# Unpacking a fourth NF4 unit inside the layers ahead of the NF4 part, with codes loaded in step and a new order of work

**Profiler page.** The page is one execution under the profiler, slowest core; times in us unless marked ns, Lnnn a source line. Parts: engine busy times, 40 slices in busy tenths (PEclk is TensorE's granted clock), DMA queues, the critical chain, the costliest instruction groups (busy, mean ns, idle before and its releaser), DMA issues.

```text
span 494.5 us, 4924 instructions; the slowest of 8 cores (463.5 to 494.5 us)
## 1 busy us (share of the span) xinstructions
PE 435.8 (88%) x1686; PEld 228.2 (46%) x1686; DVE 344.3 (70%) x495; ACT 295.1 (60%) x358; POOL 185.1 (37%) x125
## 2 busy tenths in 40 slices
PE   0224999987799999799999999999999999999995
PEld 0222645533345554345555554555535555555552
DVE  2889753777787984676896877875986999960000
ACT  0798069744545452566877876975877998840000
POOL 3300035398583752030443352443352455541000
PEclk9999999999799999788888888888889999999999
DMA  6999999955001030399569586794685899500000
GB/s 153 318 268 249 184 298 299 310 142 177 2 0 44 3 85 0 83 232 232 134 151 218 157 206 144 169 209 143 172 199 137 200 232 221 141 12 7 17 17 17
DMA packets 25737, 73.95 MB, mean 150 GB/s; under 512 B 4192, under 2 KB 7648, under 8 KB 25712
## 3 DMA queue, kind: packets, MB, share of 16 engines
q1 hardware_dynamic: 23104, 70.50, 54.3%
q0 software_dynamic: 2608, 3.15, 4.6%
HBM read 75.10 MB, written 1.68 MB: 155 GB/s over the span
## 4 chain that ended last, share of the span: by engine, by line
PE 58%; DVE 0%; issue 0%; DVEq 0%
PE nf_acc L1428 29%; PE nf_acc L1474 25%; PE nf_acc L1418 1%; PE nf_acc L1450 1%; PE nf_acc L1440 1%; PE nf_acc L1457 0%; DVE nf_o L1393 0%; PE nf_acc L1419 0%; DVEq L1240 0%
## 5 line engine op out<-in xcount | busy, mean ns | idle before, releaser
L341 DVE SCALAR_TENSOR_TENSOR nf_work<-nf_codes,nf_work 128x1024 f32<-128x1024 int32 (+1 forms) x114 | 126.9, 1165 | 29.4 <-ACT nf_work L327 29.3
L327 ACT ACTIVATE nf_work<-nf_work,offs 128x1024 f32<-128x1024 f32 (+1 forms) x129 | 131.8, 1055 | 9.3 <-DVE nf_work L341 8.1
L1428 PE MATMUL nf_acc<-w_gu,w_attn 128*128 128x410 f32 x240 | 103.8, 599 | 0.0
L1428 PEld LDWEIGHTS nf_acc<-w_gu,w_attn 128*128 128x128 f32 x240 | 52.3, 222 | 46.6 <-issue 46.0
L1474 PE MATMUL nf_acc<-nf_x,un_pool 128*128 128x410 f32 x176 | 63.2, 519 | 0.0
L362 POOL TENSOR_TENSOR w_attn<-w_attn,un_pool 128x1024 f32<-128x1024 f32 x16 | 37.7, 2355 | 62.8 <-DVE w_attn L341 62.8
L1474 PE MATMUL nf_acc<-nf_x,w_attn 128*128 128x410 f32 x176 | 61.0, 507 | 0.0
L1186 PE MATMUL ly_pO<-w_attn,ly_xnt 128*128 128x512 f32 x128 | 56.9, 596 | 0.3 <-ACT ly_xnt L987 0.3
L1474 PEld LDWEIGHTS nf_acc<-nf_x,un_pool 128*128 128x128 f32 x176 | 34.0, 194 | 29.1 <-issue 28.3
L1474 PEld LDWEIGHTS nf_acc<-nf_x,w_attn 128*128 128x128 f32 x176 | 33.4, 190 | 27.3 <-issue 27.3
L327 ACT ACTIVATE nf_work<-nf_codes,offs 128x1024 f32<-128x1024 int32 (+1 forms) x38 | 41.3, 1086 | 0.8 <-DVE un_pool L341 0.3
(11 more groups left out here) (205 smaller groups left out, 592.6 us busy)
## 6 DMA issues: line engine op xcount, KB each, us to landing
nf_codes<-in_codes SPq DMA_DIRECT2D x30, 512.0 KB, 5.9
un_pool<-in_absmax SPq DMA_DIRECT2D x48, 256.0 KB, 6.3
w_attn<-in_am SPq DMA_DIRECT2D x16, 512.0 KB, 12.4
w_attn<-in_aw SPq DMA_DIRECT2D x16, 512.0 KB, 10.7
nf_absmax<-in_absmax SPq DMA_DIRECT2D x28, 256.0 KB, 6.5
w_attn<-in_codes SPq DMA_DIRECT2D x6, 512.0 KB, 5.0
nf_codes<-in_codes SPq DMA_DIRECT2D x8, 384.0 KB, 5.3
un_pool<-in_absmax SPq DMA_DIRECT2D x10, 192.0 KB, 5.6
```

What stands on the lines that cost most here:

```text
L327: nc.scalar.activation(work[:, 0:n], (codes if i == 0 else work)[:, 0:n], ACT.Prelu, scale=scale, bias=offs[:, i:i + 1], alpha=leak).then_ ...
L341: nc.vector.scalar_tensor_tensor(out=(slots[u % len(slots)] if last else work)[:, 0:n], in0=codes[:, 0:n], scalar=offset, in1=work[:, 0:n] ...
L1428: last = mm(y, w[:, k * P:(k + 1) * P], xt[:, k], start=(k == 0 and (not odd or u == 1)), stop=(k == KC - 1 and odd))
```

**Timings so far.**

| what | before |
|---|---|
| measured time, median of 2 runs | 496.92 us (495.88 to 497.96) |
| time of the profiled execution | 496.48 us |
| its span on the slowest core (core 7) | 494.5 us, mean granted TensorE clock 0.922 |
| span of core 1, the shortest | 463.5 us, mean granted TensorE clock 0.988 |
| spans of cores 0 to 5, 6 and 7 | 463.5 to 472.2 us, 494.2 and 494.5 us |
| busy on core 7: TensorE, VectorE, ScalarE, GpSimd | 435.8, 344.3, 295.1, 185.1 us |

**Reference program.**

```python
h = concat([token_mixer(log_dt, Lambda, x), txt], axis=1)          # width 1024
h = h + layernorm(h) @ (weight0 * (block_sums(mask0) > 0)).T       # 32x32 blocks
h = h + int8_swiglu_ffn(layernorm(h))                              # 1024 -> 512 -> 1024
h = h + layernorm(h) @ (weight1 * (block_sums(mask1) > 0)).T + bias
# the NF4 part: both weights are 4-bit codes with one absmax for each 64 values
h = h + nf4_ffn(layernorm(h))                                      # 1024 -> 2752 -> 1024
# dequant: NF4[codes] * repeat(absmax, 64); each product has a LoRA term of rank 16
```

**Modification.**

`AHEAD` is the number of units that are unpacked in `layers`: 4 instead of 3. `READY`, the codes of further units that are loaded while `layers` still runs, goes from 5 to 4. Codes of a later unit `u` are now loaded only when unit `u - 7` has left its last `limit` step; before, the first seven of these loads waited for nothing. The absmax of units 3 and 4 is loaded in `layers`, not at the start of `nf4_forward`. The result `on` of the mask comparison has a space of its own in the pool; it was carved from the space that the int8 part uses later, and so the first `copy_turned_inter` waited until all masking of the second weight was done. That wait is gone. All numbers of `PLACE` were made anew.

```diff
--- before.py
+++ after.py
@@ -30,9 +30,10 @@
 COUNT = [min(P, TXT_ROWS - t * P) for t in range(TXT_TILES)] + [P] * (TOK_ROWS // P)
 FIRST = [sum(COUNT[:t]) for t in range(TILES)]
 KC = D // P
-AHEAD = 3
-READY = 5
+AHEAD = 4
+READY = 4
 INTO_SLOT = 2
+CODES_LEAD = 6
 HALF = 512
 FI = 512
 FC = FI // P
@@ -129,79 +130,79 @@
 
 PLACE = {
...
-    "mixer": (54, 114, 194, 222, 262, 298, 342, 452),
-    "sum_mask": (94, 138, 218, 258, 298, 410, 427, 443, 676, 702, 722, 735, 748, 843, 856, 869),
...
-    "spread_sum": (107, 152, 230, 284, 407, 423, 440, 456, 715, 718, 893, 897, 900, 904, 907, 911),
-    "sum_blocks": (111, 156, 234, 288, 411, 427, 510, 515, 929),
...
-    "mask_first": (168, 182, 369, 382, 426, 439, 531, 544),
...
+    "mixer": (54, 148, 182, 222, 262, 298, 342, 451),
+    "sum_mask": (94, 138, 168, 292, 394, 410, 427, 443, 676, 702, 715, 728, 741, 847, 860, 873),
...
+    "spread_sum": (107, 164, 289, 306, 407, 423, 440, 456, 754, 757, 761, 897, 900, 904, 907, 924),
+    "sum_blocks": (111, 168, 293, 310, 411, 427, 474, 478, 932),
...
+    "mask_first": (135, 209, 369, 382, 425, 438, 530, 542),
...
-    "amax_and_scales": (747, 880, 1028, 1196),
...
-    "copy_turned": (917, 983, 1153, 1294),
...
-    "scale_gate_up": (997, 1138, 1251, 1362),
...
-    "bend0": (1508, 1558, 1705),
-    "limit0": (1520, 1588, 1756),
-    "bend1": (1547, 1611, 1783),
-    "limit1": (1559, 1740, 1795),
...
-    "bend2": (1583, 1758, 1811),
...
-    "moments3": (1616, 1720, 1839, 1985),
-    "limit2": (1637, 1772, 1860),
...
-    "bend3": (1665, 1795, 1884),
...
-    "limit3": (1687, 1811, 1898),
-    "times_absmax": (1703, 1827, 1914),
-    "copy_rows3": (1717, 1827, 1987, 2028),
-    "first_half": (1914,),
...
-    "copy_right": (2031,),
...
+    "amax_and_scales": (747, 914, 1042, 1198),
...
+    "copy_turned": (900, 1078, 1173, 1296),
...
+    "scale_gate_up": (982, 1144, 1254, 1364),
...
+    "bend0": (1450, 1525, 1737, 1777),
+    "limit0": (1486, 1538, 1765, 1790),
+    "bend1": (1502, 1562, 1789, 1806),
+    "limit1": (1522, 1634, 1805, 1821),
+    "bend2": (1550, 1650, 1821, 1837),
+    "limit2": (1563, 1677, 1836, 1852),
...
+    "bend3": (1579, 1693, 1852, 1868),
+    "moments3": (1591, 1729, 1911, 1978),
...
+    "copy_rows3": (1662, 1801, 1980, 2023),
...
+    "limit3": (1713, 1749, 1867, 1883),
+    "times_absmax": (1729, 1788, 1883, 1908),
+    "first_half": (1932,),
...
+    "copy_right": (2026,),
 }
 
 
@@ -277,6 +278,8 @@
         codes, arrived, _, before = codes_of(u)
         if before is not None:
             nc.sync.wait_ge(limited[-1], before + 1)
+        elif u >= AHEAD + READY:
+            nc.sync.wait_ge(limited[-1], u - CODES_LEAD)
         nc.sync.dma_start(codes[:, 0:n], io["codes"][u * P:(u + 1) * P, 0:n]).then_inc(arrived, 16)
 
     def load_absmax(u):
@@ -303,8 +306,8 @@
     def load_ready_absmax():
 
         load_absmax(1)
-        for u in range(INTO_SLOT, AHEAD):
-            nc.sync.wait_ge(limited[-1], u - 1)
+        for u, arrived in ((2, limited[-1]), (3, limited[-1]), (4, unpacked)):
+            nc.sync.wait_ge(arrived, min(u - 1, 2))
             load_absmax(u)
 
     def load(u):
@@ -379,7 +382,8 @@
     BW = 32
     NG = D // BW
     ITEMS = 2 * KC
-    on, sums, part = take([KC, NG]), take([ITEMS]), part.rearrange("p (k g) -> p k g", g=NG)
+    on, part_right = part_right[:, KC * NG:].rearrange("p (k g) -> p k g", g=NG), part_right[:, 0:KC * NG]
+    sums, part = take([ITEMS]), part.rearrange("p (k g) -> p k g", g=NG)
     mask_loaded = [sem(f"mask_loaded{i}") for i in range(ITEMS)]
     w_loaded = [sem(f"mask_w_loaded{i}") for i in range(KC + 1)]
     summed, spread, blocks, on_ready = (sem("mask_" + n) for n in ("summed", "spread", "blocks", "on_ready"))
@@ -758,7 +762,7 @@
         mix = mixer_tasks(nc, early, io, hs, unpack["pool"], mixer_out, sem)
         mask_space = 2 * [w_attn[1][:, k] for k in range(KC)]
         masks = [m.bitcast(I32) for m in mask_space]
-        prep = masked_weight_tasks(nc, early, io, ones_blocks, own_group, w_attn, masks, qgT.rearrange("p k n -> p (k n)").bitcast(F32), unpack["pool"][:, 4 * D:4 * D + KC * D // 32],
+        prep = masked_weight_tasks(nc, early, io, ones_blocks, own_group, w_attn, masks, qgT.rearrange("p k n -> p (k n)").bitcast(F32), unpack["pool"][:, 4 * D:4 * D + 2 * KC * D // 32],
                                    [p.rearrange("p k n -> p (k n)").bitcast(F32) for p in pT], pR.rearrange("p k n -> p (k n)"), sem)
         turns_first = sum(place < PLACE["sum_blocks"][KC] for n in (0, 2, 3) for place in PLACE[f"turn_rows{n}"])
         out_taken = {"gate_and_up": up_s, "projection2": proj_added[2], "projection0": proj_added[0], "down_product": y_ready}
@@ -921,9 +925,6 @@
 
             def copy_turned_inter(t, q, i):
                 dve.wait_ge(turned, turn_order["turn_inter", t] + 1)
-                if t == 0:
-                    dve.wait_ge(prep["masked"][1], OFF_POOL)
-                    dve.wait_ge(prep["masked_right"], KC - OFF_POOL)
                 if t:
                     dve.wait_ge(down_done, t)
                 v.tensor_scalar(qiT[:], pT[0][:, 0:FC], 2 * QMAX, QMAX, ALU.min, ALU.subtract).then_inc(qiT_ready, 1)
@@ -1308,11 +1309,9 @@
                 nc.sync.dma_start(fold[:], io["fold"][:]).then_inc(fold_loaded, 16)
                 nc.sync.dma_start(la2.rearrange("p k r -> p (k r)"), io["dla"][:]).then_inc(a2_loaded, 16)
 
-            for u in range(AHEAD, 5):
-                unpack["load_absmax"](u)
             for n in range(READY, CODES_EARLY):
+                unpack["load_absmax"](n - READY + 5)
                 unpack["load_codes"](AHEAD + n)
-                unpack["load_absmax"](n - READY + 5)
             run_steps([(CODES_EARLY, HERE, lambda n, q, i: unpack["load_codes"](AHEAD + n) if n >= CODES_EARLY else None),
                        (ABSMAX_EARLY, HERE, lambda n, q, i: unpack["load_absmax"](AHEAD + n) if AHEAD + n >= 8 else None),
                        (-6, 1, load_down_lora),
```

More of the change, by code:

```diff
@@ L131 @@
     "empty_left": (0,),
-    "mixer": (54, 114, 194, 222, 262, 298, 342, 452),
-    "sum_mask": (94, 138, 218, 258, 298, 410, 427, 443, 676, 702, 722, 735, 748, 843, 856, 869),
-    "moments0": (94, 148, 580, 785),
-    "spread_sum": (107, 152, 230, 284, 407, 423, 440, 456, 715, 718, 893, 897, 900, 904, 907, 911),
-    "sum_blocks": (111, 156, 234, 288, 411, 427, 510, 515, 929),
-    "inverse_root0": (115, 169, 601, 806),
-    "normalise0": (126, 270, 612, 830),
-    "turn_rows0": (139, 298, 638, 867),
@@ L140 @@
-    "position_turns": (155,),
-    "mask_first": (168, 182, 369, 382, 426, 439, 531, 544),
[L142 to L145, removed]
-    "load_ffn": (368,),
[L147 to L157, removed]
-    "amax_and_scales": (747, 880, 1028, 1196),
-    "to_integers": (785, 917, 1065, 1233),
-    "turn_quantised": (877, 970, 1137, 1279),
-    "copy_turned": (917, 983, 1153, 1294),
[L162 to L165, removed]
@@ L188 @@
-    "limit1": (1559, 1740, 1795),
-    "add_projection2": (1574, 1702, 1826, 1977),
-    "bend2": (1583, 1758, 1811),
-    "turn_hs": (1599, 1727, 1862, 1987),
-    "moments3": (1616, 1720, 1839, 1985),
-    "limit2": (1637, 1772, 1860),
-    "inverse_root3": (1642, 1752, 1860, 1999),
-    "normalise3": (1652, 1770, 1871, 2009),
-    "bend3": (1665, 1795, 1884),
-    "take_hs": (1673, 1787, 1884, 2017),
-    "turn_rows3": (1682, 1817, 1977, 2017),
-    "limit3": (1687, 1811, 1898),
-    "times_absmax": (1703, 1827, 1914),
@@ L201 @@
-    "copy_rows3": (1717, 1827, 1987, 2028),
-    "first_half": (1914,),
-    "normalise_right": (2009,),
-    "copy_right": (2031,),
+    "mixer": (54, 148, 182, 222, 262, 298, 342, 451),
+    "sum_mask": (94, 138, 168, 292, 394, 410, 427, 443, 676, 702, 715, 728, 741, 847, 860, 873),
+    "moments0": (94, 114, 579, 784),
+    "spread_sum": (107, 164, 289, 306, 407, 423, 440, 456, 754, 757, 761, 897, 900, 904, 907, 924),
+    "sum_blocks": (111, 168, 293, 310, 411, 427, 474, 478, 932),
+    "inverse_root0": (115, 136, 600, 805),
@@ new lines @@
+    "normalise0": (126, 152, 610, 834),
+    "mask_first": (135, 209, 369, 382, 425, 438, 530, 542),
+    "turn_rows0": (139, 192, 637, 866),
+    "copy_rows0": (181, 254, 648, 886),
+    "position_turns": (192,),
+    "block_sines": (266,),
+    "position_sines": (309,),
+    "position_exps": (329,),
+    "load_ffn": (368,),
+    "block_factors": (395,),
+    "right_factors": (402,),
+    "projection0": (438, 484, 567, 602, 651, 688, 760, 796, 830, 897, 974, 1009, 1055),
+    "mixer_half": (530, 724),
@@ new lines @@
+    "take_tables": (531,),
+    "take_rows": (568, 764),
+    "add_projection0": (638, 689, 866, 1093),
+    "moments1": (650, 706, 879, 1106),
+    "inverse_root1": (672, 747, 900, 1127),
+    "normalise_ffn": (689, 775, 911, 1138),
+    "smooth": (702, 834, 997, 1154),
+    "amax_and_scales": (747, 914, 1042, 1198),
+    "to_integers": (788, 951, 1079, 1236),
```

(41 more changed lines are left out.)

**Estimate beforehand.** TensorE's NF4 matmuls on core 7, the slowest core, were taken to set the end. From 496.9 us, -0.5 (new order), +0.5 (delayed chain step) and -0.5 (mask comparison and removed wait) gave 496.4 us, between 490 and 500.

**Effect.**

| | kernel before | changed kernel |
|---|---|---|
| measured time, median | 497.20 us (10 executions, 495.88 to 497.99) | 501.94 us (11 executions, 475.08 to 503.34) |
| its executions | all ten near 497 us | nine from 500.7 to 503.3 us, two at 475.08 and 476.61 us |
| time and span of the profiled execution | 496.48 and 494.5 us | 502.24 and 500.2 us |
| busy on the slowest core: TensorE, VectorE, ScalarE, GpSimd | 435.8, 344.3, 295.1, 185.1 us | 438.3, 348.6, 295.5, 188.3 us |

The account below looks back on a forecast made before the run.

Parts of the forecast that it names:

- the low clock of cores 6 and 7: TensorE in the NF4 part: core 7, the slowest, has clock 0.81 from 210 to 360 us; nothing in the change aims at that.
- the new order would save 0.5 us: In the layers: the new places end at 2026 instead of 2031, taken as -0.5 us.
- The sum starts from 496.9 us: Whole kernel: the starting time from which 0.5 us net was taken, with core 7 at clock 0.81 from 210 to 360 us.
- a full clock "near 472 us": Core 7 at clock 1.00 from 210 to 360 us would end like core 1, some 25 us sooner; chance one in ten.
- The fourth unit comes off engines that are not the limit after 203 us: NF4 part: unpacking one more unit in the layers is worth 0 us on core 7, at most 0.3 us on core 1.
- The loads in step with the unpacking: Loads of codes: pacing only eases the DMA (0.82 busy on core 7, 210 to 260 us); nothing on the path waits.
- One more unit in the layers delays a chain step by 0.5 us: In the layers: 4.2 us ScalarE, 4.7 us VectorE and 2.4 us GpSimd mostly fit idle time; +0.5 us for delay.
- The mask comparison with its own space and the wait that is gone: In the layers: separate space for the mask comparison and no wait of the first inter copy, together -0.5 us.

**Why the prediction was wrong.**

The prediction was 496.4 us, between 490 and 500, with a chance of 0.09 for a kernel more than 2% faster. Measured was a median of 501.94 us, with two executions of eleven at 475.08 and 476.61 us, and a ratio of 0.957 by those two.

**The main cause of the measured "faster" is the granted clock of TensorE and not the code.** In the first measurement a pair of cores (0 and 1, 2 and 3, and so on) either fell to clock 0.81 or did not. In the traces of it the level begins 7 to 12 us after the first NF4 matmul and lasts 160 to 163 us, and the NF4 part then took 290 to 293 us and not 262 to 265 us. All ten executions of the kernel before took some 497 us, which is its time in the profiled execution with such a pair; of the changed kernel nine of eleven had such a pair (500.7 to 503.3 us) and two had none. The number that settles it: the kernel before, byte for byte, took 472.5 us on another occasion, where in twelve executions no pair had the low level, and there the changed kernel took 476.1 us beside 472.3 us, a ratio of 1.008 (1.005 to 1.011). At the low level the ratio is the same, 502.1 to 497.2 us or 1.010. The change costs some 4 us; the clock gave 25 us to the two executions that were compared, which leaves the 21 us from 497 to 476 us. That these two were compared with ten at the low level is luck.

Whether the change makes the low level a little rarer stays open. If the kernel before met it as often as the changed one, in 9 of 11, ten in a row come with a chance of (9/11)^10 = 0.13, so the two counts don't tell them apart. In the later sessions a core above 490 us was seen in 2 of 54 executions of the kernel before and in 4 of 34 of the kernels with the later part of the new order, too few to tell either.

Two steps of the prediction failed: that the low clock of cores 6 and 7 would be there again after the change, and that the new order would save 0.5 us. Step by step:

- *The sum starts from 496.9 us, and so takes over the clock 0.81 from 210 to 360 us; a full clock "near 472 us" had "one chance in ten".* This step failed for the measured time and ratio. The way to faster was named with its mechanism and nearly its time (475 to 477 us), but its chance was too small. I had taken the clock of cores 6 and 7 in one profiled execution as a property of those cores. It was a draw that every execution makes anew: in the changed kernel's executions each of the four pairs was hit in some and spared in others. The table of spans, six cores at 463.5 to 472.2 us and two at 494 us at the same work, said that a time of either level was to be had. The working had a slip too: core 1 ended 31.0 us sooner than core 7, not 25; what sets the time at full clock is the slowest of eight, there core 0 with 472.2 us.
- *The new order saves 0.5 us, read from its last place, 2026 for 2031.* This step failed for the kernel's own time. The order costs about 4 us. A place number is a plan: it says when an operation should start if every duration is as planned. Here, on core 5, TensorE's waits ahead of the second and third gate products of the int8 part grew from 1.3 to 3.3 us and from 1.9 to 2.9 us, and after such a wait the product ran at half clock (3.60 us for 1.90 us). By the median of the cores the third gate product started 27.0 us after the first and not 22.6 us, of which 2 us came back by the fourth. With only the places from 520 on new this stays (27.0 us apart, 475.4 us); with only the places below 520 new it is gone (22.6 us, 472.2 us). Three things in the plan make the waits, as the trace shows them: two blocks of masking (5.8 us) stand ahead of the smoothing of the third tile on GpSimd where one stood (2.9 us); on VectorE the copy of the second tile now stands behind the maxima that wait for this smoothing, and ahead of the addition that TensorE needs; and the maximum of the inner part (1.04 us) stands ahead of the copy of the third tile. None of the three was tried by moving it alone.
- *The fourth unit comes off engines that are not the limit after 203 us: worth 0 to 0.3 us.* Right in kind. From the first NF4 matmul to the end it was 263.1 us before and 262.4 us after, at the full clock, where the cores of one kernel differ by 1 us.
- *The loads in step with the unpacking: nothing on the path waits for it.* Right within the noise: without the pacing the executions at full clock took 475.8 us, with it 476.1 us.
- *One more unit in the layers delays a chain step by 0.5 us.* None of it shows: with the unit taken back the time was 476.5 us and the NF4 part began no sooner (208.9 against 208.0 us). Its 4.2 us of ScalarE and 4.7 us of VectorE went into idle time.
- *The mask comparison with its own space and the wait that is gone: -0.5 us.* Nothing of it shows: the kernel with these and only the first places new took 472.2 us beside 472.3 us of the kernel before, a ratio of 1.002 (0.999 to 1.004). A gain of 0.5 us could hide behind a loss by those first places.

The Trainium skill, "TensorE: Matmul & The Clock Gate", Part 1, tells of a peak-current limiter that takes "the whole die" to 13/16 of the clock (0.8125) once three of its cores run dense matmuls, and holds it while the load lasts. The level agrees with the 0.81 of the rows. The rest does not agree: in the profiled execution of the changed kernel cores 0 and 1 had it and cores 2 and 3 of the same die had not, the level went back to 1.00 at 380 us under the same load, and in the twelve executions of the kernel before on the later occasion all eight cores ran the NF4 part at mean clocks of 0.977 to 0.992. Of the fifteen dies that had low cores in the changed kernel's first executions, ten were low as a whole and five in one pair only. Here the measurement decides.

The half clock after a wait is in the rows as well: eight matmuls of 512 columns took 1.89 us, and 3.60 us right after TensorE had waited 3.26 us, with the granted clock at 0.50 from 1.1 us before they began. By the same page, Part 1, the array runs at 1.2 GHz when it has been idle and at 2.4 GHz once it is busy; the trace agrees in the two levels.

**What to carry to other kernels.**

Look at the spans and granted clocks of all cores before anything else: if cores with equal work end 25 us apart, the time before is one of two levels, and a change of 1% can't be judged until both kernels are seen at the same one. Repeat the unchanged kernel as an experiment of its own; here that run, with the changed kernel repeated beside it, turned 4% faster into 1% slower. And do not take a gain from the numbers that an order was made from: compare the waits of the limiting engine between two landmarks that both orders have, as the gate products here, and for each wait that grew look at what now stands ahead of the operation that ends it.

**What the runs showed of the hardware.**

- In the first measurement the level 0.81 fell on neighbouring pairs of cores: in the changed kernel's twelve executions the low cores were always whole pairs (25 of 48). The two pairs of a die often went together, but not always: ten dies were low as a whole, five in one pair only and nine not at all. In the traces the level began 7 to 12 us after the first NF4 matmul and ended 160 to 163 us later with TensorE still fully busy.
- How often it comes differs widely: 9 of 11 executions of the changed kernel on the first occasion, and by its times all 10 of the kernel before; 0 of 12 for the same code as the latter on the later one.
- In four executions of the later sessions (538.7 to 545.7 us) the four cores of one die had a mean clock of 0.82 to 0.88 and spans of 519 to 544 us, below the 0.92 to 0.94 that a stretch at 0.81 makes. What it comes from is open; no trace of one is kept.
- GpSimd and VectorE slow each other when both work on masked weights: two `mask_right` on VectorE took 4.08 us beside `mask_off` on GpSimd in the changed kernel (core 5) and 2.36 us in the kernel before, where GpSimd was at it for part of them only; a `mask_off` took 2.90 us beside them and 1.88 us (7.53 us for four) later. The kernel with only the first places new had the 4.08 us too (cores 2 and 5) and lost nothing by it. The Trainium skill, "SBUF — State Buffer", section "SBUF: two separate sides", says that a VectorE operation with two inputs in SBUF and a GpSimd operation that reads SBUF take one pair of ports in turns; these rows agree.
